# A transformer block in float32: the residual stream kept with features on the partitions

### What does this kernel compute?

```python
mod = silu(c) @ wmod                       # six vectors per sequence: sa, ca, ga, sb, cb, gb
ga, gb = signed, at least 0.25 in size
h = layernorm(x) * (1 + ca) + sa
q, k, v = h @ Wq.T + bq, h @ Wk.T + bk, h @ Wv.T + bv       # 16 heads of 8
scores = (q . k) * 8 ** -0.5 * exp(-alpha * |i - j|)
x = x + ga * ((softmax(scores) @ v) @ Wo.T + bo)
h = layernorm(x) * (1 + cb) + sb
cw = top-2 of softmax(h @ Wr) over 16 experts, zero elsewhere
y = (silu(h @ Sg) * (h @ Su)) @ Sd + sum_e cw[e] * ((silu(h @ Wg[e]) * (h @ Wu[e])) @ Wd[e])
x = x + gb * y                             # the output
```

### What was edited?

A second copy of x, transposed, comes in as an input (x_t) and is loaded into the space of the raw expert weights (xt, 8 KB in each of the 128 partitions) as soon as these have been split; SP issues it behind the stacks of chunk 1. xt is the residual stream from then on, with features on the partitions. POOL adds the gated bias to it (`biased`: two TENSOR_SCALAR of 128x256 for a chunk). DVE adds the gated projection straight from PSUM (`scaled_onto_x`: x = psum * gate + x, two SCALAR_TENSOR_TENSOR of 128x256). This is done at the end of quad 4 (quad 3 in chunk 3). res_turn transposes xt itself, and ACT copies the result to x_all for the second layernorm (`x2_take`). The experts' sum is added to xt in the same way by DVE from PSUM; its transposes and ACT's scalings go. The output is stored by feature, [128, 2048], and turned on the host. The projection of the keys moves from ahead of the first half of the turns to behind it. In chunk 3 res_turn moves from late in quad 3 to quad 4, behind the first half of the turns. In the first chunk of units the leftovers from attn_turn on move one unit later. `route_c` moves from quad 4 to quad 5 in chunk 2.

```diff
                                       sb("var_e2", [P, TT]), sb("rstd2", [P, TT]))
+        xt = wgu_sb[:].rearrange("p u h d -> p (u h d)")[:, 0:NB * SEQ]
...
         attn = sb("attn", [P, TT * QUAD, NG, HD])
-        attn_t, res_t = sb("attn_t", [P, CHUNK]), sb("res_t", [P, CHUNK])
+        attn_t = sb("attn_t", [P, CHUNK])
...
-        def tiles_of(ap):
-            return ap[:].rearrange("p (t k) -> p t k", t=TT)
+        def seq_of(c, b):
+            return xt[:, (c * BPC + b) * SEQ:(c * BPC + b + 1) * SEQ]
...
+            def out_of(c):
+                cols = slice(c * CHUNK, c * CHUNK + CHUNK)
+                sp.dma_start(out[:, cols], xt[:, cols]).then_inc(s_out, 16)
...
                         stack(c, g)
+                if c == 1:
+                    sp.wait_ge(s["wlo_ok"], NU)
+                    sp.dma_start(xt, x_t).then_inc(s["ld_xt"], 16)
             weights_out(0)
...
                         sp.wait_ge(s["y_added"], c)
-                        sp.dma_start(out_v[:, (c - 1) * TT:c * TT, :], xs_of(c - 1)).then_inc(s_out, 16)
+                        out_of(c - 1)
...
                     weights_out(c + 2)
-            c = NCHUNK - 1
             for b in range(BPC):
-                rows = slice(c * TT + BPC * b, c * TT + BPC * b + BPC)
+                cols = slice((NB - BPC + b) * SEQ, (NB - BPC + b + 1) * SEQ)
                 sp.wait_ge(s["y_added"], NCHUNK + b)
-                sp.dma_start(out_v[:, rows, :], x_all[:, rows, :]).then_inc(s_out, 16)
+                sp.dma_start(out[:, cols], xt[:, cols]).then_inc(s_out, 16)
...
+            def biased(c):
+                pool.wait_ge(s["ld_xt"], 16)
+                pool.wait_ge(s["gabo_ok"], 1)
+                for b in range(BPC):
+                    at = c * BPC + b
+                    last = nc.gpsimd.tensor_scalar(seq_of(c, b), seq_of(c, b), 1.0, ga_bo[:, at:at + 1], ALU.mult, ALU.add)
+                last.then_inc(s["xb_ok"], 1)
...
                     negdiff(i, q)
+                    if q == 2 and i:
+                        biased(i - 1)
...
                                             act_hi[:, (i * NU + u) % FR, :].bitcast(F32), ALU.subtract).then_inc(s["alo_ok"], 1)
-                    if i == 0 and u == 6:
+                    if i == 0 and u == 0:
+                        biased(NCHUNK - 1)
+                    if i == 0 and u == 7:
                         ln2_root(NCHUNK - 1)
-                    if i == 0 and u == 7:
                         ln2_shift(NCHUNK - 1)
...
-            def gated(c):
-                act_e.wait_ge(s["wo_done"], c + 1)
-                for b in range(BPC):
-                    last = affine(res_t[:, seq_cols(b)], ps_m[:, seq_cols(b)], c * BPC + b, mod_t[:, GA, :], ga_bo)
-                last.then_inc(s["rt_ok"], 1)
+            def x2_take(c):
+                act_e.wait_ge(s["rx_done"], c + 1)
+                nc.scalar.activation(xs_of(c), ps_m[:].rearrange("p (t d) -> p t d", t=TT), ACT.Copy).then_inc(s["x2_ok"], 1)
...
                 last = i == NCHUNK - 1
-                if q == 3 and i:
-                    (gated if last else attn_take)(i - 1)
-                if q == 5 and not last:
-                    qk_hi_of(i + 1, 1, ps_m)
+                if q == 3 and i and not last:
+                    attn_take(i - 1)
+                if q == 6 and i and not last:
+                    x2_take(i - 1)
...
                     h2(i - 1)
-                if q == 4 and prev and nxt:
-                    gated(i - 1)
+                if q == 5 and nxt:
+                    qk_hi_of(i + 1, 1, ps_m)
+                if q == 4 and not nxt:
+                    x2_take(i - 1)
...
-            def affine_y(c, b):
-                at = c * BPC + b
-                return nc.scalar.activation(y_t[:, seq_cols(b)], ps_y[c % 2][:, seq_cols(b)], ACT.Identity,
-                                            scale=mod_t[:, GB, at:at + 1])
-
-            def y_gated(c):
-                act_e.wait_ge(s["down_done"], c * NU + NU)
-                for b in range(BPC):
-                    last = affine_y(c, b)
-                last.then_inc(s["yt_ok"], 1)
...
                         upper(i - 1, NU - 1)
-                    if i and u == LAG_D - 1:
-                        y_gated(i - 1)
...
                             out_t(c, 1)
-                        if u == 2:
+                        if u == 3:
                             attn_take(c)
-                        if u == 3:
-                            gated(c)
                         if u == 5:
+                            x2_take(c)
+                        if u == 6:
                             weights_take(c - 1)
...
             upper(c, NU - 1)
-            act_e.wait_ge(s["down_done"], NCHUNK * NU)
-            for b in range(BPC):
-                affine_y(c, b).then_inc(s["yt_ok"], 1)
...
+            def scaled_onto_x(c, b, ps, gate):
+                at = c * BPC + b
+                return nc.vector.scalar_tensor_tensor(seq_of(c, b), ps[:, seq_cols(b)], mod_t[:, gate, at:at + 1],
+                                                      seq_of(c, b), ALU.mult, ALU.add)
...
             def residual(c):
-                dve.wait_ge(s["rx_done"], c + 1)
-                nc.vector.tensor_tensor(xs_of(c), xs_of(c), ps_m[:].rearrange("p (t d) -> p t d", t=TT),
-                                        ALU.add).then_inc(s["x2_ok"], 1)
-                dve.wait_ge(s["x2_ok"], c + 1)
+                dve.wait_ge(s["wo_done"], c + 1)
+                dve.wait_ge(s["xb_ok"], c + 1)
+                for b in range(BPC):
+                    last = scaled_onto_x(c, b, ps_m, GA)
+                last.then_inc(s["rt_ok"], 1)
...
                     qk_lo_of(i + 1, 0, ps_m)
-                if q == (4 if i == NCHUNK - 1 else 6) and i:
-                    residual(i - 1)
...
                     ln_mean(i + 1, stats, mv, "stats_ok", "mv_ok")
+                if q == (4 if nxt else 3) and prev:
+                    residual(i - 1)
...
                 if q == (6 if nxt else 4) and prev:
+                    dve.wait_ge(s["x2_ok"], i)
...
                         route_b(i - 2)
-                    if q == 4:
+                    if q == (5 if nxt else 4):
                         route_c(i - 2)
...
             def y_add(c):
-                dve.wait_ge(s["yx_done"], c + 1)
-                nc.vector.tensor_tensor(xs_of(c), xs_of(c), ps_x[:].rearrange("p (t d) -> p t d", t=TT),
-                                        ALU.add).then_inc(s["y_added"], 1)
+                dve.wait_ge(s["down_done"], c * NU + NU)
+                for b in range(BPC):
+                    last = scaled_onto_x(c, b, ps_y[c % 2], GB)
+                last.then_inc(s["y_added"], 1)
...
                                             ALU.mult).then_inc(s["act_ok"], 1)
-                    if i and u == LAG_D + 1:
+                    if i and u == LAG_D - 1:
                         y_add(i - 1)
...
                             residual(c)
-                        if u == 5:
+                        if u == 6:
+                            dve.wait_ge(s["x2_ok"], c + 1)
...
                                     ALU.subtract).then_inc(s["alo_last"], 1)
+            dve.wait_ge(s["down_done"], NCHUNK * NU)
             for b in range(BPC):
-                dve.wait_ge(s["yx_done"], NCHUNK + b)
-                rows = x_all[:, c * TT + BPC * b:c * TT + BPC * b + BPC, :]
-                nc.vector.tensor_tensor(rows, rows, tiles_of(ps_turned[b])[:, BPC * b:BPC * b + BPC, :],
-                                        ALU.add).then_inc(s["y_added"], 1)
+                scaled_onto_x(c, b, ps_y[c % 2], GB).then_inc(s["y_added"], 1)
...
                 pe.wait_ge(s["rt_ok"], c + 1)
-                transpose4(ps_m, tiles(res_t)).then_inc(s["rx_done"], 1)
+                transpose4(ps_m, xt[:, c * CHUNK:c * CHUNK + CHUNK].rearrange("p (t k) -> p t k", t=TT)).then_inc(s["rx_done"], 1)
...
                         project_o(i - 1)
-                if q == 5 and nxt:
-                    if i:
-                        pe.wait_ge(s["rt_ok"], i)
-                    else:
-                        pe.wait_ge(s["qk_lo_ok"], 3)
-                    project(i + 1, 1, ps_m)
...
+
+            def middle(i, q):
+                if q == 5 and i < NCHUNK - 1:
+                    if i:
+                        pe.wait_ge(s["rt_ok"], i)
+                    else:
+                        pe.wait_ge(s["qk_lo_ok"], 3)
+                    project(i + 1, 1, ps_m)
+                if q == 4 and i == NCHUNK - 1:
+                    res_turn(i - 1)
...
                         attn_turn(i - 1)
-                    if q == 3:
-                        res_turn(i - 1)
...
                         turn(i - 1, QUADS - 1, 0)
+                    middle(i, q)
...
                 if u == 0 and i > 1:
-                    pe.wait_ge(s["yt_ok"], i - 1)
+                    pe.wait_ge(s["y_added"], i - 1)
...
-
```

(22 more changed lines are left out.)

19 lines of the change are left out of this document (7 added, 12 removed).

### What did one profiled run look like?

One profiled execution on the slowest core, in us unless ns is written; L12 is line 12 of the kernel. 1 busy time (PEld: TensorE's weight loads), 2 busy tenths in 40 slices (PEclk: granted clock), 3 DMA queues, 4 the chain that ended last, 5 costly groups with the idle time before them and its releaser, 6 DMA issues.

```text
span 252.2 us, 5824 instructions
## 1 busy us (share of the span) xinstructions
PE 231.9 (92%) x1838; PEld 170.1 (67%) x1838; DVE 187.9 (74%) x791; ACT 166.0 (66%) x328; POOL 184.8 (73%) x332
## 2 busy tenths in 40 slices
PE   1894999998999989999999998999999999999994
PEld 1544655766767767657768665676888886888882
DVE  1349769998867987888888797667856686766662
ACT  4342778867857588776695668677566758655661
POOL 8007988999998899988998789705686544756650
PEclk9998699999999999999999999999999999999999
DMA  5854600471000660003746300013334440036111
GB/s 163 250 214 98 155 1 4 108 201 28 3 1 17 173 148 3 3 0 76 203 118 198 89 3 5 3 39 116 98 93 133 115 125 3 0 131 202 50 42 42
DMA packets 16158, 21.76 MB, mean 86 GB/s; under 512 B 3008, under 2 KB 7488, under 8 KB 16000
## 3 DMA queue, kind: packets, MB, share of 16 engines
q1 hardware_dynamic: 16128, 21.39, 30.2%
HBM read 12.34 MB, written 1.18 MB: 54 GB/s over the span
## 4 chain that ended last, share of the span: by engine, by line
PE 64%; DVE 19%; ACT 5%; POOL 4%; issue 4%; DMA 1%; SPq 0%; DVEq 0%; ACTq 0%
PE bank L821 64%; DVE sc L645 10%; POOL sc L268 4%; ACT h_t L304 2%; DVE sc L784 1%; ACT pr L349 1%; DMA wmod_sb<-in_w_mod 1%; DVE qk L569 1%; DVE mx L645 1%; ACT L506 1%; DVE stats L550 1%; DVE wgu_lo L666 1%; DVE wd_lo L668 1%; DVE pr L778 1%; DVE x_all L587 0%
## 5 line engine op out<-in xcount | busy, mean ns | idle before, releaser
L268 POOL TENSOR_SCALAR sc<-sc,mx 128x256 f32<-128x256 f32 x256 | 122.0, 497 | 22.0 <-DVE mx L645 21.8
L645 DVE CUSTOM_DVE_ANT_0 sc<-bank,decay 128x256 f32<-128x256 f32 x256 | 91.7, 419 | 21.3 <-PE bank L821 21.0
L349 ACT ACTIVATE pr<-bank 128x512 f32<-128x512 f32 x128 | 69.6, 596 | 20.7 <-PE bank L821 20.5
L821 PE MATMUL bank<-id_f,sc 128*128 128x128 f32 x512 | 70.5, 282 | 2.0 <-ACT pr L349 1.5
L293 POOL TENSOR_TENSOR act_lo<-sc,act_hi 128x512 fp32r<-128x512 f32 x35 | 45.4, 1298 | 36.6 <-ACT act_hi L486 36.6
L821 PEld LDWEIGHTS bank<-id_f,sc 128*128 128x128 f32 x512 | 58.2, 144 | 15.0 <-issue 8.2
L778 DVE TENSOR_TENSOR pr<-bank,cwb 128x512 f32<-128x512 f32 x32 | 22.1, 689 | 19.1 <-PE bank L821 18.4
L821 PE MATMUL bank<-pr,v_one 128*32 128x256 f32 x512 | 34.7, 389 | 0.0
L506 ACT ACTIVATE bank<-bank 128x512 f32<-128x512 f32 x32 | 18.7, 584 | 21.0 <-PE bank L821 20.8
L821 PE MATMUL bank<-h_hi,wgu_hi 128*128 128x512 f32 x72 | 28.9, 401 | 0.0
L784 DVE TENSOR_TENSOR sc<-pr,bank 128x512 f32<-128x512 f32 x36 | 24.7, 687 | 5.1 <-PE bank L821 2.2
(11 more groups left out here) (100 smaller groups left out, 274.1 us busy)
## 6 DMA issues: line engine op xcount, KB each, us to landing
cwb<-cw_dram SPq DMA_DIRECT2D x64, 128.0 KB, 3.0
qk_st<-qk SPq DMA_DIRECT2D x60, 128.0 KB, 2.7
wgu_sb<-in_w_gu SPq DMA_DIRECT2D x1, 1152.0 KB, 7.9
x_all<-in_x SPq DMA_DIRECT2D x1, 768.0 KB, 7.1
out_dram<-x_all SPq DMA_DIRECT2D x3, 256.0 KB, 3.2
wd_sb<-in_w_d SPq DMA_DIRECT2D x1, 576.0 KB, 9.1
x_all<-in_x SPq DMA_DIRECT2D x1, 256.0 KB, 2.9
wmod_sb<-in_w_mod SPq DMA_DIRECT2D x1, 256.0 KB, 3.4
```

The lines of the kernel that those rows point to most:

```text
L268: last = nc.gpsimd.tensor_scalar(sc[:, n % RING, t, :], sc[:, n % RING, t, :], -1.0, mx[:, n % RING, t:t + 1], ALU.mult, ALU.add)
L349: nc.scalar.activation(pr[:, n % RING, :, :].rearrange("p a b -> p (a b)"), turn_bank(i, n)[:], ACT.Exp, scale=-1.0).then_inc(s["exp_done" ...
L645: last = nc.vector.tensor_tensor_reduce(sc[:, n % RING, t, :], ps_s[n % SB][:, t * SEQ:t * SEQ + SEQ], decay[:, t, :], 1.0, NEG, ALU.mult, ...
L821: return nc.tensor.matmul(o, l, r, start=start, stop=stop, skip_group_check=not check, is_transpose=transpose or None)
```

### How long did it take before?

| | |
|---|---|
| median of 3 runs | 251.93 us (251.69 to 252.29) |
| the profiled execution | 254.03 us, span 252.2 us from first to last instruction |
| granted TensorE clock, mean | 0.986 |
| PE busy | 231.9 us (92%) |
| PEld busy | 170.1 us (67%) |
| DVE busy | 187.9 us (74%) |
| ACT busy | 166.0 us (66%) |
| POOL busy | 184.8 us (73%) |

### What happened to the run time?

The kernel now needs 1.4% less time.

The changed kernel takes **248.27 us** (median of 4 runs, 247.93 to 248.70); the kernel before takes 252.11 (4 runs beside it, 251.69 to 252.34). The ratio is 0.9861, with a 95% interval from 0.9841 to 0.9880: 3.8 us or 1.4% faster. The forecast was 248.5.

The account below looks back on a forecast made before the run. TensorE's instruction stream was taken as the bound, with GpSimd alone able to replace it. Terms 1.1 + 1.0 + 0.4 + 1.1 - 0.15 = 3.4 us, off the median 251.93, gave 248.5 us; range 247.6 to 250.4.

Parts of the forecast that it names:

- (a): Whole kernel: the forecast itself comes true, 248.5 us, own range 247.6 to 249.3; chance 0.64.
- Expert units: Units of chunks 1 to 3: removing y_turn's transposes from PE gains 0.36 us each, 1.1 in all.
- End: After the last matmul: DVE reads the sums directly and the stores are issued earlier, gaining 1.0 us (0.9 to 1.05).
- Start of the units: Leftovers of the last attention chunk move one unit later, removing PE's wait for normalised heads: 0.4 us (0 to 0.53).
- Chunk 3: Attention, chunk 3: the pair moves into DVE's idle time at quad 3's end, shortening PE's waits: 1.1 us (0 to 1.4).
- The cap by GpSimd: Chunk 3: GpSimd's run of 24 comes at most 0.9 us earlier, which bounds that chunk's gain.
- Chunks 1 and 2: Attention: pair and bias gain or cost nothing; the key projection's extra switch costs 0.15 us over three chunks.
- It just fits: Chunk 1, quad 3: GpSimd with the bias pair is done at 71.8, and the turn starts at 72.03.
- (b): Chunk 3 and units' start: waits only change their name, 1.5 us of gain lost, 250.0 us; chance 0.17.
- (c): Chunks 1 to 3: GpSimd becomes the bound, its bias pair entering the path for 2.8 us, 251.3 us; chance 0.10.
- (d): Chunk 1: the load of x_t comes late, though hidden up to 13 us; chance 0.03.
- (e): Attention chunks: GpSimd locks out DVE's fused pairs, making the kernel slower, 252.8 to 254.8 us; chance 0.06.

Follow-up runs that it names:

- turns_back: The changed kernel with four transposes, read by nobody, put back in the place of y_turn in chunks 1 to 3: 249.45 us.
- attention_half: The kernel before with only the attention's part of the change; expert output and end stay as before: 250.44 us, ratio 0.9936.
- routing_later: The changed kernel with, in chunk 3, routing's last part moved to quad 5 and the weights' turn and copy to quad 7: 247.75 us.
- c3_undone: The changed kernel with, in chunk 3, the residual pair back behind quad 4's first head and its transposes behind that quad's values: 248.85 us.
- bias_4more: The changed kernel with four unused GpSimd operations of 128x256 added ahead of quad 3 in chunks 1 to 3: 251.12 us, ratio 0.9952.
- hole_filled: The changed kernel with four unused DVE statistics behind quad 4's first head in chunk 3, their 96-byte buffer allocated ahead of xn: 250.40 us.
- hole_again: The same kernel as hole_filled, against the changed kernel, run once more beside it: 250.23 us, ratio 0.9939.
- hole_moved: The kernel of hole_filled with its 96-byte buffer allocated behind all others, same instructions: 249.11 us, ratio 0.9873.
- shift_64: The changed kernel with an unused buffer of 64 bytes a partition ahead of the weights, no instruction added: 248.54 us, ratio 0.9872.

### Why was the prediction right?

The likeliest case, (a), came true with its sum: 3.4 forecast, 3.8 measured, 3.64 in the rows by stage. The terms missed by up to 0.3 us to both sides and in part cancelled.

- **Expert units.** Right in kind; the term was mis-sized. I took the distance across the unit with the transposes (0.36) and didn't look at the unit behind it, which ran 0.1 longer as well. Each y_turn was worth 0.45 by the traces, in all 1.37 for 1.1 (turns_back). The pair behind unit 4 held up nobody, as said.
- **End.** 0.95 for 1.0. The runs of 1 KB instead of 512 bytes gave nothing that the stores' times show: the two stores of 128 KB land 1.9 us behind their issue in both kernels.
- **Start of the units.** 0.44 for 0.4. It stays when the expert output is undone (attention_half); no run undoes it alone. A second effect was missed: moving one unit later brought a loss of 0.15 around unit 8, where ACT now waits for GpSimd's root ahead of a silu that PE needs. That is read from the trace; no run tests it.
- **Chunk 3.** 0.95 for 1.1. The step that was off is "Both waits of PE could go, 1.40 us". I had seen that the pair left quad 4, but the statistics and the routing stayed ahead of quad 5's heads, and these alone made DVE late by 0.52 (routing_later took it away). So the sign "under 0.3 in sum" for PE's waits for DVE in chunk 3 did not come. Priced at nothing without a reason was the transposes' move behind the scores, which goes with 0.38 of the 0.95 (c3_undone), so the two misses of this term stood against each other. The cover that I doubted, ACT's copy, was there: done 0.6 us before the statistics. The cap by GpSimd (its run of 24 at most 0.9 earlier) did not bind: counted from c0 q3, that run starts 1.0 us earlier in the changed kernel than before, and in routing_later 0.2 earlier still, while the units there gain 0.6.
- **Chunks 1 and 2.** The pair and GpSimd's bias cost nothing, as said. "It just fits" was nearly so: 0.65 us was left in chunk 1, against the 0.2 that I had worked out. The sign of the key projection's term was wrong, by a tenth of a microsecond in all.
- **Rivals.** (b) didn't come: no wait of DVE for ACT's copy. (c) didn't come, but bias_4more shows that it begins 0.65 us further on. (d): the load landed in 5.8 us, with 12.4 from its issue to its use. (e): the six fused halves of the attention's chunks 1 to 3, all beside a busy GpSimd, took 0.477 to 0.485, the two at the end with GpSimd idle 0.476 and 0.484. The Trainium skill ("SBUF — State Buffer", SBUF: two separate sides) names, beside a faster mode of DVE, a DVE operation's two SBUF inputs against a GpSimd operation that reads SBUF as what takes the shared lock; by these rows the scalar from SBUF doesn't count as the second.
- For the load the Trainium skill ("DMA: Bandwidth & Descriptors", Two cost components) would give an estimate of 4.4 us; the trace has 5.8.
- **From the trace to the median.** The forecast laid the 2.1 us between the profiled execution (254.03) and the median (251.93) to "what lies around the span and the profiling". That part is the same in all executions, 1.7 to 1.9 us (254.03 less 252.2, 251.92 less 250.1). The 2.1 us is that execution's late start, inside the span. Taking the difference over was sound all the same, since no term of the sum lies in the start.

### What carries over to other kernels?

When work leaves an engine that was late, look at all that stands ahead of the operation that others wait for: the piece that you take out is only one of them, and the order of the rest may be worth as much (0.57 us here, by moving the routing's last part on DVE and the turn and the copy of its weights). Price a piece on TensorE by the distance over two units, not one, when the mark from which you count stands right behind it. And when an experiment adds a buffer, allocate it last, or its address is a second edit.

### What was not expected of the hardware?

- **Where buffers lie can slow TensorE's stream.** The same matmuls of 128x512 in 4-byte elements start 0.2267 us apart when their buffers lie as in the changed kernel (2.04 a unit of 9), and 0.2333 apart with all from xn on shifted by 96 bytes a partition (2.10), at the same granted clock of 1.00; 1.2 us over the kernel. hole_filled, hole_again and hole_moved differ in nothing but the place of that one buffer. A shift by 64 bytes, of the weights too (shift_64), or by 4096 from xn on (bias_4more) changes nothing. The addresses themselves are not in the record. Worked out from the list of allocations with every buffer rounded up to 32 bytes, which is a guess, h2_hi, h2_lo, act_hi and act_lo start at multiples of 64 bytes where the units take 2.04 us and 32 beyond one where they take 2.10; packed without rounding neither is so, and the multiple of 64 that the expectation of hole_moved names is not shown. What is shown is the shift. The attention showed no such loss. Which of the shifted buffers it is was not tried.
- **A switch leaves a trace in the next unit.** Behind four transposes or eight small matmuls the first matmul of 512 columns has 0.32 us to the next instead of 0.23, and the following unit takes 2.14 to 2.18 us instead of 2.04, with no wait in it. The unit is counted from that first matmul, so the matmul's own 0.09 is the larger part of it; the rest is small gaps behind it. Why is open.
- **The start of an execution varies by some 2 us**, in the same instructions, ahead of quad 3 of chunk 0. A part of it goes with the granted clock: behind PE's wait of 3.4 us at c0 q1 the clock is at 0.50 for a shorter or a longer stretch, and the way to c0 q3 takes 8.3 to 8.5 us in some traces and 9.2 to 9.9 in the others, of whichever kernel. Spans of single executions are to be compared from behind that point.
